# Earlier snapshots of P1, normalising x at another place, and waits bank by bank in the last projection

**Profiler page.** How to read it: one execution, slowest core, us unless ns; L and a number is a source line. 1 busy time by engine, 2 the same in 40 slices (tenths; PEclk the granted TensorE clock), 3 DMA queues, 4 the chain that set the end, 5 groups by cost and what they waited for, 6 DMA issues and landing times.

```text
span 744.4 us, 9417 instructions
## 1 busy us (share of the span) xinstructions
PE 715.2 (96%) x3338; PEld 590.3 (79%) x3338; DVE 448.5 (60%) x692; ACT 318.3 (43%) x560; POOL 398.0 (53%) x397
## 2 busy tenths in 40 slices
PE   7999999999979989998999999999999999999997
PEld 6887887887868777886888887877878787887786
DVE  6576245646745574558655355757575666758663
ACT  4678534334152343444378533334233514433240
POOL 4569586465553636429258576455655556324241
PEclk9999999999999998999999999999999999999999
DMA  6104420402101010103045350106210610432673
GB/s 223 46 32 172 165 85 29 169 29 86 57 28 57 29 57 29 57 29 98 1 170 201 111 197 29 57 30 195 108 37 24 231 57 29 141 114 97 245 281 114
DMA packets 21901, 73.49 MB, mean 99 GB/s; under 512 B 2784, under 2 KB 2784, under 8 KB 18912
## 3 DMA queue, kind: packets, MB, share of 16 engines
q1 hardware_dynamic: 21856, 72.89, 27.7%
HBM read 55.06 MB, written 17.83 MB: 98 GB/s over the span
## 4 chain that ended last, share of the span: by engine, by line
PE 73%; DVE 12%; ACT 7%; issue 3%; POOL 3%; DMA 1%; SPq 0%; DVEq 0%; ACTq 0%; POOLq 0%
PE bank L1158 23%; PE bank L1160 22%; PE bank L1159 22%; DVE hb L992 3%; DVE hb L935 2%; PE bank L1298 2%; PE bank L1259 2%; DVE h_lo L996 1%; DVE rb L833 1%; POOL wop_lo L455 1%; PE bank L1250 1%; ACT wop_hi L541 1%; ACT wop_hi L550 1%; ACT wop_hi L544 1%; ACT p L635 1%
## 5 line engine op out<-in xcount | busy, mean ns | idle before, releaser
L444 POOL TENSOR_TENSOR wop_lo<-raw,wop_hi 128x512 fp32r<-128x512 f32 x80 | 82.7, 1033 | 156.9 <-ACT wop_hi L541 152.4
L1158 PE MATMUL bank<-xt_hi,wop_hi 128*128 128x512 f32 x352 | 139.1, 395 | 5.1 <-DVE u L918 3.8
L1159 PE MATMUL bank<-xt_lo,wop_hi 128*128 128x512 f32 x352 | 138.0, 392 | 0.0
L1160 PE MATMUL bank<-xt_hi,wop_lo 128*128 128x512 f32 x352 | 137.8, 391 | 0.0
L1051 DVE TENSOR_TENSOR f<-f,bank 128x512 f32<-128x512 f32 x112 | 77.0, 687 | 75.8 <-PE bank L1160 75.7
L1158 PE MATMUL bank<-xb_hi,wop_hi 128*128 128x512 f32 x272 | 109.8, 404 | 13.3 <-ACT p L635 10.3
L1160 PE MATMUL bank<-xb_hi,wop_lo 128*128 128x512 f32 x272 | 106.8, 393 | 0.0
L1159 PE MATMUL bank<-xb_lo,wop_hi 128*128 128x512 f32 x272 | 106.7, 392 | 0.0
L444 POOL TENSOR_TENSOR wop_lo<-wsum,wop_hi 128x512 fp32r<-128x512 f32 x80 | 101.5, 1290 | 0.0
L1160 PE MATMUL bank<-h_hi,wd_lo 128*128 128x512 f32 x256 | 99.6, 389 | 0.0
L1159 PE MATMUL bank<-h_lo,wd_hi 128*128 128x512 f32 x256 | 99.6, 389 | 0.0
(11 more groups left out here) (118 smaller groups left out, 1186.6 us busy)
## 6 DMA issues: line engine op xcount, KB each, us to landing
raw<-in_w_in SPq DMA_DIRECT2D x40, 512.0 KB, 3.8
raw_down<-in_w_down SPq DMA_DIRECT2D x16, 512.0 KB, 3.4
q_dram<-rb SPq DMA_DIRECT2D x4, 1024.0 KB, 4.9
ra<-q_dram SPq DMA_DIRECT2D x4, 1024.0 KB, 7.2
ra<-u_dram SPq DMA_DIRECT2D x4, 1024.0 KB, 4.9
y_dram<-ra SPq DMA_DIRECT2D x3, 1024.0 KB, 9.3
f<-in_x SPq DMA_DIRECT2D x8, 256.0 KB, 6.1
raw<-in_w_v SPq DMA_DIRECT2D x4, 512.0 KB, 5.2
```

What stands on the lines that cost most here:

```text
L444: pool.tensor_tensor(wop(wop_lo, gamma, op, ops), src, f32(wop(wop_hi, gamma, op, ops)), ALU.subtract)\
L1158: pe.matmul(out, w[0], a[0], start=first, stop=False, skip_group_check=onto)
L1159: pe.matmul(out, w[0], a[1], start=False, stop=False, skip_group_check=onto)
L1160: return pe.matmul(out, w[1], a[0], start=False, stop=last, skip_group_check=onto)
```

**Starting point.**

| | before |
|---|---|
| time, median of 3 runs | 746.15 us |
| profiled execution, time / span | 746.37 us / 744.4 us |
| TensorE matmul busy | 715.2 us (96%) |
| VectorE busy | 448.5 us (60%) |
| GpSimd busy | 398.0 us (53%) |
| ScalarE busy | 318.3 us (43%) |
| mean granted TensorE clock | 0.990 |
| TensorE idle until ScalarE's P1 copy (L635) | 10.3 us in 14 waits, the longest 4.0 |
| TensorE idle until VectorE's u3 sum (L918) | 3.8 us in 4 waits |

**Task.**

```python
xn = layernorm(x)
q = k = elu(heads(xn @ Wqk + bqk));  v = heads(silu(xn @ Wv + bv));  u = silu(xn @ Wu + bu)
kv  = einsum('bhnd,bhne->bhde', k, v)
out = einsum('bhnd,bhde->bhne', q, kv)
s = (u * (layernorm(out) * ln_g + ln_b)) @ Wo + bo
g = silu((silu(xn @ w_gate.T) * (xn @ w_up.T)) @ w_down.T)      # hidden size 2048
y = x + s * g
```

**Patch.** In every step ScalarE takes the snapshot of gate(c) ahead of rounding the weights of up(c), instead of behind it. The normalising of the second pair's x moves from the end of steps 3 and 5 to steps 4 and 6, behind the silu of the gate and ahead of the rounding of gate(c+1)'s weights. On VectorE the four lo parts of y tile 1 are taken one by one behind the last four additions of the down projection, instead of all behind the last one. The output projection of tile 0 no longer waits for all four banks before its first matmul: it waits for each bank before that bank's first matmul, and goes through them in the order BA, BB, BD, BC.

```diff
--- before.py
+++ after.py
@@ -772,9 +772,11 @@
                 h_his(NCP * p, up(p, 0))
                 for c in range(1, NCP):
                     C = NCP * p + c
+                    snapshot(gate(p, c))
                     weight_his(up(p, c))
-                    snapshot(gate(p, c))
                     gate_silus(gate(p, c))
+                    if p == 0 and c in (4, 6):
+                        x_normals(c // 2)
                     if c < NCP - 1:
                         weight_his(gate(p, c + 1))
                     elif p == 1:
@@ -798,8 +800,6 @@
                         wv_his(1, range(4, 5))
                         x_op_his(range(3, 4))
                     h_his(C, up(p, c))
-                    if p == 0 and c in (3, 5):
-                        x_normals(2 + c // 4)
             y_his(1)
             zgs(NT - 1)
             f_silus(1)
@@ -1136,7 +1136,8 @@
                 f_add(2 * NCP - 1, n)
                 if n < NK:
                     s_take(0, n)
-            y_los(1)
+                else:
+                    y_los(1, range(n - NK, n - NK + 1))
             y_products(NT - 1)
             y_los(2)
             for m in range(NK):
@@ -1310,16 +1311,11 @@
 
             def project_out(t):
 
-                if t == 0:
-                    pe.wait_ge(c11_done, LAST + 1)
-                    pe.wait_ge(u2_done, LAST + 1)
-                    pe.wait_ge(c21_done, LAST + 1)
-                    pe.wait_ge(c12_done, LAST + 1)
-                elif t == 1:
+                if t == 1:
                     pe.wait_ge(s_taken, NK)
                 elif t == 2:
                     pe.wait_ge(zg_done, NK * NT)
-                else:
+                elif t == 3:
                     pe.wait_ge(s_taken, 2 * NK)
                 y = [(y_part(xb_hi, xt_hi, t)[:, k, :], y_part(xb_lo, xt_lo, t)[:, k, :]) for k in range(NK)]
                 wo = [[(wo_of(wop_hi, k)[:, m * P:(m + 1) * P], wo_of(wop_lo, k)[:, m * P:(m + 1) * P])
@@ -1328,7 +1324,9 @@
                     for k in range(NK):
                         pe.wait_ge(wo_split, k + 1)
                         pe.wait_ge(y_split, k + 1)
-                        for m in range(NK):
+                        for m, done in ((BA, c11_done), (BB, u2_done), (BD, c21_done), (BC, c12_done)):
+                            if k == 0:
+                                pe.wait_ge(done, LAST + 1)
                             last = product(bank[s_bank(t, m)][:, :], wo[k][m], y[k], k == 0, k == NK - 1)
                             if k == NK - 1:
                                 last.then_inc(s_ready, 1)
```

**Predicted.** TensorE, busy 96% of the span, was taken to bound the kernel, so only its waits counted. Terms 11.9 + 4.5 + 2.8 = 19.2 us took 746.15 to about 727 us, range 723.5 to 731.5.

**Outcome.** Change in run time: -2.6%.

The kernel takes 727.11 us after the change (median of 4 runs) against 745.75 us before (median of 4 runs). The ratio is 0.9738, with a 95% interval of 0.9703 to 0.9772. One execution of the changed kernel that took 2449 us is left out of the ratio; the other three lie between 725.24 and 727.36 us, with a median of 726.86.

A forecast was written before the change was run, and what follows sets the result against it.

The forecast's parts named there:

- The main cause: Two steps where TensorE waits for the P1 copy behind normalising of x: 7.9 us idle and 4.0 us clock loss back, 11.9 us.
- The clock: Behind the two 3.96 us idle stretches, half-speed work at granted clock 0.66 and 0.53 loses 1.7 and 2.35 us, 4.0 in all.
- Ordinary steps: Nine steps with the copy behind weight rounding: 0.20 us idle plus slow restart, estimated 0.5 us a step, 4.5 us.
- Steps bounded by VectorE: Three steps of the second pair: VectorE's normalising of z ends the wait, which stays, so no gain there.
- The bank waits: Output projection at the end starts 1.25 us late, taken as the wait for the last bank despite a weight named as releaser.
- the tail: The end of the kernel: the late output projection and the wait for the lo parts together give about 2.8 us.
- the lo parts of y: Next output projection waits 1.53 us for four in a row; between the additions, all but one fit VectorE's idle gaps.

**Why the prediction was right, and where one term was not.**

- **The main cause.** TensorE, which bounds the kernel, waited in 14 column steps until ScalarE had copied the first product out of its PSUM bank (the snapshot, P1). ScalarE made this copy only behind other work of its own, and in two steps of the first pair this work included 2.93 us of normalising. Those two steps fell from 36.4 and 37.1 us to 30.5 each, 12.4 of the 19.0 us between the spans; the prediction had put 11.9 us on idle time and lower clock there. With the normalising moved alone they fell by 11.3 us and the kernel took 735.2 us; with all of the change but the normalising put back it took 733.0 us, between 727.1 and 745.8.
- **The two edits share this part.** In a long step the copy stood behind 2.9 us of normalising and behind 2.2 us of weight rounding. Taking away the rounding alone cut TensorE's idle from 3.96 to 2.09 us and the step by 3.4 and 4.1 us; taking away the normalising alone cut the step by 5.3 and 6.0 us. Both together gave 5.9 and 6.6, so the gains don't add up. The 3.4 and 4.1 us come from an execution in which the clock stayed up behind the stop of 2.09 us. Two of the four executions of that kernel took 3 to 4 us longer at a lower mean clock (0.990 and 0.993), so a part of the lower clock may have come back in them; no trace shows it.
- **The clock.** Behind the two idle stretches of 3.96 us the granted clock was 0.66 and 0.53 over 5 us, that is, partly at the level of 1.2 GHz. The prediction priced the work lost by this at 4.0 us. A long step lost 5.87 and 6.55 us, of which 3.96 are idle and about 0.4 the restart, as measured at the shorter stops, so 1.5 and 2.2 us, 3.7 together, are the clock. After the change it stays at 1.00 there. This fits what the Trainium skill says in "TensorE: Matmul & The Clock Gate", section "What's actually happening": the array's clock is reduced by default, and the engine's own activity releases it.
- **Ordinary steps.** In nine steps the copy stood behind the weight rounding alone. Predicted was 0.5 us in each, measured are 0.57 to 0.60, 5.3 us instead of 4.5. TensorE's rows around one such stop, before the change:

```profile
116.64 0.39 PE L1159 MATMUL bank<-xt_lo,wop_hi 128*128 128x512 f32 x1
116.86 0.39 PE L1160 MATMUL bank<-xt_hi,wop_lo 128*128 128x512 f32 x1
...
117.45 0.50 PE L1158 MATMUL bank<-xb_hi,wop_hi 128*128 128x512 f32 x1 [0.20 <-ACT p L635]
...
117.79 0.40 PE L1159 MATMUL bank<-xb_lo,wop_hi 128*128 128x512 f32 x1
```

  A matmul lasts 0.39 us, but the next one starts 0.23 us after it. So an idle time of 0.20 us stands for a start that comes 0.36 us late (0.59 instead of 0.23): 0.16 us of overlap are lost with it. The next start comes 0.11 us late again (0.34), and a few later ones make up the rest. A stretch of 2.09 us of idle costs 0.38 us more than itself, one of 0.20 us costs 0.39 more: in these two cases the restart is a price for the stop, not for its length.
- **Steps bounded by VectorE.** Three steps of the second pair were predicted as unchanged, and they are (0.03 us or less each). There the copy now comes early, but VectorE's normalising of z (the attention output) still holds back the sums that TensorE needs next: the stop for the copy is gone and the wait for the sum grew from 0.91 to 1.42 us.
- **The bank waits.** The prediction read a stop of 1.25 us ahead of the output projection of tile 0 as the wait for the last of four PSUM banks, although the profile names a weight (`wop_lo`) as its releaser, and put it at 1.25 us. The first addition of the down projection behind it came 1.53 us earlier in the tail (the time from VectorE's last u2 sum to the end): the idle time and 0.28 us of restart. The reading is borne out: GpSimd starts that weight 6.11 us into the tail in both kernels, and the stop is gone.
- **The step that failed: the lo parts of y.** Ahead of the output projection of tile 1 TensorE waited 1.53 us for four lo parts in a row, which the change takes one by one between the last additions into f, the sum of the down projection. The prediction said that all but one of the four would be done in VectorE's idle gaps there and that nothing behind would refill the gain of 1.53 us. They were placed there, but at the same time GpSimd makes its four output additions, and the two engines slow each other: a lo part took 1.2 to 1.3 us instead of 0.64, the additions into f came 1.7 us apart instead of 1.36, and TensorE waited 0.62 and then 0.51 us. The interleaving was worth only 0.25 to 0.4 us: with the lo parts in a row again the projection started 31.78 us into the tail, against 31.53 and 31.39 in two runs with them interleaved. With GpSimd's additions held until the lo parts were done it started at 29.93, and the tail was 66.86 us against 68.52. So the tail gave 1.6 us and not 2.8. That the sum came out at 727 all the same is in part luck: the steps gave 1.3 us more than predicted, the tail 1.2 less.
- **Who slows whom.** The Trainium skill states in "SBUF — State Buffer", section "Who interferes with whom", that a VectorE instruction with two SBUF inputs contends with a GpSimd instruction that reads SBUF, that one with at most one SBUF input does not (outside certain modes), and that DMA never contends with a compute engine. The traces agree: beside the additions of GpSimd the lo parts (two SBUF inputs) took up to 1.33 us, while the additions into f, which read one operand from a PSUM bank, stayed at 0.67 us; and with transfers at a share of 0.68 but GpSimd nearly idle (0.22 of 2.60 us) the lo parts took 0.64 us.

**What to carry to other kernels.**

An engine that works in program order should give out what the bounding engine waits for before it does work that is needed later; look for a short copy that stands behind long work, and read from the timeline how late it is. Price a stop of TensorE above its idle time: here such a stop cost 0.4 us more for the restart, and the two longest another 1.5 to 2.2 us at the lower clock. Before placing VectorE work in a gap, look at what GpSimd does in the same microseconds: a gap that is idle on one engine is not free if the two then slow each other.

**What the runs showed of the hardware that was not expected.**

- A stop of TensorE cost nearly the same on top of its idle time at two very different lengths: 0.39 us with 0.20 us of idle, and 0.38 us with 2.09 us at an unchanged clock. Of this, 0.16 us is the overlap of one matmul with the next that the idle time in a row leaves out.
- Where VectorE's and GpSimd's operations with SBUF operands met, VectorE lost the larger share: beside GpSimd's additions a lo part went from 0.64 to between 1.16 and 1.33 us and a y product from 0.62 to 1.45, while the additions went from 1.26 to 1.59 and 1.73 us. The 1.26 us were measured beside VectorE's additions into f, which read a PSUM bank and stayed at 0.69 us.
- The part before the u2 sum of the first up group differs by up to 2.6 us between executions (that sum lies between 103.24 and 105.86 us), while the steps behind it repeat within 0.03 us. A single time can't show an effect of 1 us here; a step in the trace can.
